# The high part of q and k: a bitwise AND instead of a product and two subtractions

## The chip, the cores and the metric

One core of a Trainium2 chip runs the whole program. The time is device microseconds of one execution, from the program's start to its end; several executions are compared by their median. The profiled execution is one more run, whose span (first to last instruction) and rows are read below.

## What is computed

The reference is one transformer layer on 4096 tokens of width 256, all in float32:

```python
x = x + attention(layernorm(x), W_qkv, W_out)       # 16 heads of 16, causal, ALiBi bias
x = x + moe(layernorm(x), gate_weight, e_bias, w1, w2, w3, shared_gate, shared_up, shared_down)
```

Inside the attention, `qkv = x @ W_qkv` is split into q, k and v, q is scaled by `hd ** -0.5`, and scores, softmax and the product with v follow. The mixture of experts routes each token to 8 of 64 experts by sigmoid scores and adds a shared expert.

## The kernel before

Four stages run one behind the other, each a block of its own with a barrier at its end: `project` (first layer norm, q, k and v), `attend_and_route` (attention, second layer norm, routing, shared expert), `experts`, and `add_up`. Only `project` is touched.

`project` takes the tokens in NB = 8 blocks of 512. The order of work is written out by hand per engine, with semaphores between the engines; the blocks 2 to 5 run in a loop of two, the others are written out. For block b:

- VectorE first normalizes the block ahead, b + 1 (`normalize`: four `bn_stats`, four `bn_aggr`, `var_eps`, a reciprocal of ScalarE's root, four `xn`), then makes the high parts of block b, then copies v from PSUM to `vpad`.
- TensorE makes q and k of block b (MC = 4 parts m of 128 rows, two of q and two of k, each into a PSUM bank of its own, L519), then transposes `xn` of block b + 1 (L490), then makes v of block b (L527).
- ScalarE takes the root for block b + 1, evicts each bank m as `whole` (L562) and again, times 4097, as `lifted` (L563), then copies the transposed `xn_t` of block b + 1 (L549).
- GpSimd subtracts the high part from `whole` and gives the low part (L483).
- SyncE loads `xin` of block b + 2 (L455), stores each `parts[:, m]` (512 KB, L447) once its low part is done, and then stores `vpad` (1024 KB, L450).

Before attention, each q and k is so split into two float32 numbers, `parts[:, m, 0]` with the upper 12 bits of the significand and the remainder `parts[:, m, 1]`, whose products are summed in the scores. The high part is made by the product with 4097: `lifted = 4097 w`, `upper = lifted - w` (L598), `high = lifted - upper` (L601).

The bank of part m is free for the next block when `lifted_done` has counted (TensorE's wait ahead of L519); `whole[:, m]` is free when `low_done` has counted (ScalarE); `parts[:, m]` is free when `qk_stored[m]` has (VectorE's wait ahead of L601). At the end of the stage SyncE waits for all stores; the next stage begins with loads of constants, queries and keys.

Of the kernel before, what the change touches and what calls it, by code (L numbers as in the profile page):

```python
# [33 lines left out]
I32 = mybir.dt.int32  # L34
ACT = mybir.ActivationFunctionType
ALU = mybir.AluOpType
AX = mybir.AxisListType

P = 128
# [5 lines left out]
QB = 512  # L45
# [9 lines left out]
MAX_ROWS = HJ * PARTS  # L55
TOP_ROW = QK_ROWS + PARTS
ROWS = TOP_ROW + MAX_ROWS
LIFT = 4097.0
HIGH_BITS = -4096
VW = 32  # L60
MASKED = -1e30
# [290 lines left out]
def wait(eng, semaphore, value):  # L352

    if not isinstance(value, int) or value > 0:
        eng.wait_ge(semaphore, value)


def wait_apart(eng, semaphore, value, paced):


    wait(eng, semaphore, value)
    eng.sem_inc(paced, 1)


def project(nc, scope, sb, sem, x, w_qkv, gate_w, s_gate, s_up, s_down, c_ident, c_q_rows, c_k_rows,
            q_rows_d, k_rows_d, qk_d, v_d, pair, single, mix, misc, ident, g_t, sg_t, su_t, sd_t):

    MC = 2 * D // P
# [11 lines left out]
    xn = sb(scope, "xn", [P, 2, TB, D])  # L380
    xn_t = sb(scope, "xn_t", [P, 2, DC, QB])
    whole = sb(scope, "whole", [P, MC, QB])
    lifted = sb(scope, "lifted", [P, MC, QB])
    upper = sb(scope, "upper", [P, MC, QB])
    parts = sb(scope, "parts", [P, MC, PARTS, QB])
    vpad = sb(scope, "vpad", [P, 2, TB, H, VW])
    banks = [single[0], single[1], mix, misc]
# [14 lines left out]
    xt_copied = sem(scope, "xt_copied")  # L402
    qk_ready = sem(scope, "qk_ready")
    whole_done = sem(scope, "whole_done")
    lifted_done = sem(scope, "lifted_done")
    upper_done = sem(scope, "upper_done")
    high_done = sem(scope, "high_done")
    low_done = sem(scope, "low_done")
    rows_copied = sem(scope, "rows_copied")
# [6 lines left out]
    def blocks(eng, body):  # L416

        body(0, 0, 0)
        body(1, 1, 0)
        with eng.Fori(1, NB // 2 - 1) as r:  # L420
            for half in range(2):
                body(2 * r + half, half, r)
        body(NB - 2, 0, NB // 2 - 1)
        body(NB - 1, 1, NB // 2 - 1)

    def follows(b):

        return not isinstance(b, int) or b + 1 < NB

    with nc.Block() as block:  # L430
# [56 lines left out]
        @block.tensor  # L487
        def _(pe):
            def turn(dst, src, rows):
                return nc.tensor.transpose(dst, src, ident[0:rows, 0:rows])  # L490


            pe.wait_ge(weights_in, 16 * 6)
            for c in range(DC):
                turn(misc[:, c * E:(c + 1) * E], gate_n[:, c * P:(c + 1) * P], E)
                for f in range(FS // P):
                    turn(pair[0][:, 0, c * FS + f * P:c * FS + (f + 1) * P], sg_n[:, f, c * P:(c + 1) * P], P)
                    turn(pair[0][:, 1, c * FS + f * P:c * FS + (f + 1) * P], su_n[:, f, c * P:(c + 1) * P], P)
                    last = turn(pair[1][:, 0, f * D + c * P:f * D + (c + 1) * P], sd_n[:, c, f * P:(f + 1) * P], P)
            last.then_inc(turned, 1)  # L500
            pe.wait_ge(turned_out, 4)

            def turn_block(b, half):

                wait(pe, xn_done, TB * (b + 1))
                wait(pe, xt_copied, b)
                for n in range(TB):
                    for c in range(DC):
                        last = turn(pair[0][:, c, n * P:(n + 1) * P], xn[:, half, n, c * P:(c + 1) * P], P)
                last.then_inc(xt_ready, 1)  # L510

            turn_block(0, 0)

            def body(b, half, r):
                wait(pe, xt_copied, b + 1)
                for m in range(MC):
                    wait(pe, lifted_done, MC * (b - 1) + m + 1)
                    for c in range(DC):
                        last = nc.tensor.matmul(banks[m][:], wq[:, c, m * P:(m + 1) * P], xn_t[:, half, c, :],  # L519
                                                start=(c == 0), stop=(c == DC - 1))  # L520
                    last.then_inc(qk_ready, 1)
                if follows(b):
                    turn_block(b + 1, 1 - half)
                wait(pe, v_copied, b)
                for n in range(TB):
                    for c in range(DC):
                        last = nc.tensor.matmul(v_out[n], xn_t[:, half, c, n * P:(n + 1) * P],  # L527
                                                wq[:, c, 2 * D:3 * D], start=(c == 0), stop=(c == DC - 1))
                last.then_inc(v_ready, 1)

            blocks(pe, body)

        @block.scalar
        def _(act):
            act.wait_ge(turned, 1)
            nc.scalar.copy(g_t[:], misc[:, 0:DC * E].rearrange("p (c e) -> p c e", c=DC)).then_inc(turned_out, 1)
            nc.scalar.copy(sg_t[:], pair[0][:, 0, :].rearrange("p (c f) -> p c f", c=DC)).then_inc(turned_out, 1)
            nc.scalar.copy(su_t[:], pair[0][:, 1, :].rearrange("p (c f) -> p c f", c=DC)).then_inc(turned_out, 1)
            nc.scalar.copy(sd_t[:], pair[1][:, 0, :].rearrange("p (f d) -> p f d", d=D)).then_inc(turned_out, 1)

            def root_of(b):
                wait(act, var_eps_done, b + 1)
                wait(act, rstd_done, b)
                nc.scalar.activation(std[:], var_eps[:], ACT.Sqrt).then_inc(std_done, 1)

            def copy_turned(b, half):
                wait(act, xt_ready, b + 1)
                wait(act, v_ready, b - 1)
                nc.scalar.copy(xn_t[:, half], pair[0][:]).then_inc(xt_copied, 1)  # L549

            root_of(0)
            copy_turned(0, 0)

            def body(b, half, r):
                if follows(b):
                    root_of(b + 1)
                for m in range(MC):
                    wait(act, qk_ready, MC * b + m + 1)

                    wait(act, low_done, MC * (b - 1) + m + 1)  # L560
                    scale = HD ** -0.5 if m < MC // 2 else 1.0
                    nc.scalar.activation(whole[:, m], banks[m][:], ACT.Copy, scale=scale).then_inc(whole_done, 1)  # L562
                    nc.scalar.activation(lifted[:, m], banks[m][:], ACT.Copy, scale=LIFT * scale).then_inc(lifted_done, 1)  # L563
                if follows(b):
                    copy_turned(b + 1, 1 - half)

            blocks(act, body)

        @block.vector
        def _(dve):  # L570
            dve.wait_ge(vpad_set, 4)

            def normalize(b, half, r):
                wait(dve, x_in[half], 16 * r + 16)
                for n in range(TB):
                    nc.vector.bn_stats(stats[:, n, :], xin[:, half, n, :]).then_inc(stats_done, 1)
                for n in range(TB):
                    wait_apart(dve, stats_done, TB * b + n + 1, dve_paced)
                    nc.vector.bn_aggr(meanvar[:, n, :], stats[:, n, :]).then_inc(var_done, 1)
                wait(dve, var_done, TB * (b + 1))  # L580
                nc.vector.tensor_scalar_add(var_eps[:], meanvar[:, :, 1], EPS).then_inc(var_eps_done, 1)
                wait(dve, std_done, b + 1)
                nc.vector.reciprocal(rstd[:], std[:]).then_inc(rstd_done, 1)
                wait(dve, rstd_done, b + 1)
                wait(dve, xt_ready, b - 1)
                for n in range(TB):
                    nc.vector.tensor_scalar(xn[:, half, n, :], xin[:, half, n, :], meanvar[:, n, 0:1], rstd[:, n:n + 1],
                                            ALU.subtract, ALU.mult).then_inc(xn_done, 1)

            normalize(0, 0, 0)  # L590

            def body(b, half, r):
                if follows(b):
                    normalize(b + 1, 1 - half, r + half)
                for m in range(MC):
                    n = MC * b + m
                    wait(dve, lifted_done, n + 1)
                    nc.vector.tensor_tensor(upper[:, m], lifted[:, m], whole[:, m], ALU.subtract).then_inc(upper_done, 1)  # L598
                    wait(dve, upper_done, n + 1)
                    wait(dve, qk_stored[m], 16 * b)  # L600
                    nc.vector.tensor_tensor(parts[:, m, 0], lifted[:, m], upper[:, m], ALU.subtract).then_inc(high_done, 1)  # L601
                wait(dve, v_ready, b + 1)

                wait(dve, v_stored[half], 16 * r)
                nc.vector.tensor_copy(vpad[:, half, :, :, 0:HD],
                                      pair[1][:].rearrange("p a (n h w) -> p (a n) h w", h=H, w=HD)).then_inc(v_copied, 1)

            blocks(dve, body)


# [1121 lines left out]
```

## Time and profile before

| | us |
|---|---|
| median of 3 runs | 2548.7 |
| lowest and highest | 2538.67, 2557.96 |
| the profiled execution, its own time | 2546.55 |
| its span, first to last instruction | 2544.7 |

The mean clock that TensorE was granted over the span is 0.921 of full speed.

How to read the rows below. A row of the timeline gives the start in us, the time in us, the engine, the line of the kernel, the operation, the tile that it writes and those that it reads, shapes, a count, and in brackets the idle time before it with what ended it. Starts of an engine's neighbouring rows may overlap a little, because a row counts from issue to completion. A row of the windows gives, for each stretch, its length, the busy time of the five engine rows (PE is TensorE, PEld its weight loads, DVE is VectorE, ACT ScalarE, POOL GpSimd) with the instructions in brackets, TensorE's granted clock as a share of full speed, the busy share of the DMA engines, and GB/s. SPq is SyncE's queue issuing transfers.

### The profile page before, as it was taken

What the parts mean: (1) busy time and instruction counts of PE and PEld (TensorE: products, weight loads), DVE (VectorE), ACT (ScalarE), POOL (GpSimd) and SP (SyncE); (2) the same over time, 40 slices, a digit from 0 to 9 for tenths busy, and PEclk for the clock granted to TensorE, in tenths of its full rate; (3) what the DMA queues carried; (4) which work ended last, traced back from release to release, by engine and by line L of the source; (5) the groups of instructions that cost most, each with busy time, mean ns of one, the idle gap of its engine ahead of it and who ended that gap; (6) DMA issues with size and microseconds to landing.
All of it is one profiled execution on the core that took longest, in us unless ns stands there. A gap on an engine that the chain in (4) does not pass through costs nothing. (4 is left out here: it accounts for less than half of the span.)

```text
span 2544.7 us, 39775 instructions
## 1 busy us (share of the span) xinstructions
PE 2169.6 (85%) x14238; PEld 1118.2 (44%) x14238; DVE 1741.1 (68%) x3484; ACT 1311.3 (52%) x1736; POOL 612.2 (24%) x579
## 2 busy tenths in 40 slices
PE   7827999999999999999999999998989884498881
PEld 4413444344344444444434444444444453476771
DVE  6929888987888878887787778777756444132332
ACT  3300666776666666666666666665554431133330
POOL 3500111112000023000500050041050517466662
PEclk9955899999999999999999999999998877699996
DMA  5771344445222233222322132132121201499997
GB/s 195 281 162 43 110 127 124 125 132 168 57 60 60 59 99 100 60 61 57 93 64 60 54 90 61 50 89 53 50 68 51 61 6 28 130 224 206 208 203 224
DMA packets 248628, 264.21 MB, mean 104 GB/s; under 512 B 39610, under 2 KB 189796, under 8 KB 248360
## 3 DMA queue, kind: packets, MB, share of 16 engines
q1 hardware_dynamic: 206952, 200.25, 28.1%
q0 software_dynamic: 38288, 54.87, 9.4%
q10 hardware_dynamic: 3216, 6.82, 1.1%
q8 instruction: 106, 1.74, 0.3%
q14 instruction: 66, 0.54, 0.1%
HBM read 174.98 MB, written 119.47 MB: 116 GB/s over the span
## 5 line engine op out<-in xcount | busy, mean ns | idle before, releaser
L1225 DVE TENSOR_REDUCE maxima<-ring 128x1 f32<-128x512 f32 (+3 forms) x2176 | 1285.4, 638 | 370.2 <-PE ring L886 197.3
L1078 ACT ACTIVATE probs<-pair 128x1024 f32<-128x1024 f32 (+3 forms) x1152 | 1044.9, 954 | 378.3 <-PE pair L915 279.4
L886 PE MATMUL ring<-keys,queries 50*128 50x512 f32 (+3 forms) x2176 | 759.7, 462 | 47.8 <-DVE maxima L1225 25.4
L886 PEld LDWEIGHTS ring<-keys,queries 50*128 50x128 f32 x2176 | 321.9, 189 | 651.0 <-DVE maxima L1225 503.0
L939 PE MATMUL mix<-probs,vals 128*32 128x512 f32 (+3 forms) x4608 | 585.0, 580 | 17.0 <-ACT mixed L1099 17.0
L915 PE MATMUL pair<-queries,keys 58*128 58x512 f32 (+3 forms) x2304 | 546.0, 430 | 30.8 <-ACT probs L1078 13.8
L915 PEld LDWEIGHTS pair<-queries,keys 58*128 58x128 f32 x2304 | 282.5, 190 | 126.5 <-issue 34.3
L1211 POOL DMA_INDIRECT slots<-rows,index x256 | 250.2, 977 | 156.9 <-DVE index L1428 80.8
L1197 POOL TENSOR_TENSOR total_in<-total,chosen 128x64 f32<-128x64 f32 x8 | 2.8, 353 | 1000.7 <-DVE chosen L1391 1000.7
L1670 POOL DMA_INDIRECT acc<-ye,slot_n x128 | 197.3, 1541 | 121.3 <-ACT ye L1614 89.3
L939 PEld LDWEIGHTS mix<-probs,vals 128*32 128x32 f32 x4608 | 91.3, 108 | 149.0 <-issue 102.2
L1170 POOL DMA_DIRECT2D slots<-empty x64 | 46.8, 731 | 375.3 <-PE pair L915 240.3
L1614 ACT ACTIVATE ye<-ring,slot_n 128x256 f32<-128x256 f32 x128 | 53.7, 471 | 146.7 <-DMA acc<-ye,slot_n 131.0
L1088 ACT COPY top_out<-pair 8x512 f32<-8x512 f32 x32 | 18.4, 575 | 212.5 <-PE pair L949 212.5
L1635 DVE COPY slot_t<-pair 128x512 f32<-128x512 f32 x64 | 44.3, 692 | 120.3 <-PE pair L1559 120.3
L1569 PE MATMUL ring<-slot_t,w_t 128*128 128x256 f32 x512 | 124.3, 387 | 0.2 <-DVE xhid L1645 0.2
L1645 DVE TENSOR_TENSOR xhid<-ring,xsilu 128x256 f32<-128x256 f32 x64 | 27.2, 425 | 122.9 <-ACT xsilu L1606 122.9
L886 PE MATMUL pair<-keys,queries 50*128 50x512 f32 (+3 forms) x128 | 49.5, 769 | 70.7 <-DMA bias<-in_L_ffn_e_bias 50.4
L1579 PE MATMUL ring<-w_t,xhid 128*128 128x256 f32 x256 | 71.9, 405 | 41.4 <-ACT ye L1614 41.3
L1452 DVE TENSOR_REDUCE maxima<-pair 128x2 f32<-128x1024 f32 (+3 forms) x64 | 69.7, 1167 | 48.7 <-PE pair L891 48.4
L1569 PEld LDWEIGHTS ring<-slot_t,w_t 128*128 128x128 f32 x512 | 95.0, 196 | 11.4 <-issue 0.5
L891 PE MATMUL ring<-eye,masks 64*128 64x64 bf16 x992 | 91.6, 203 | 0.0
(162 smaller groups left out, 1758.2 us busy)
## 6 DMA issues: line engine op xcount, KB each, us to landing
keys<-qk_parts SPq DMA_DIRECT2D x864, 64.0 KB, 2.4
vals<-v_padded SPq DMA_DIRECT2D x144, 256.0 KB, 2.8
w_n<-in_L_ffn_w SPq DMA_DIRECT2D x192, 128.0 KB, 3.7
slots<-empty POOLq DMA_DIRECT2D x64, 324.0 KB, 3.2
slot_n<-slots SPq DMA_DIRECT2D x64, 324.0 KB, 4.7
qk_parts<-parts SPq DMA_DIRECT2D x32, 512.0 KB, 2.8
queries<-qk_parts SPq DMA_DIRECT2D x192, 64.0 KB
v_padded<-vpad SPq DMA_DIRECT2D x8, 1024.0 KB, 5.8
```

What stands on the lines that cost most here:

```text
L886: last = nc.tensor.matmul(into[:, 0:QB - hidden], queries[rows, u % QUERIES_KEPT, l, n * P:(n + 1) * P], keys[rows, u % 2, l, key_slot(u, ...
L891: last = nc.tensor.matmul(into[:, c * HALF:(c + 1) * HALF], masks[half:half + HALF, c, :], eye[half:half + HALF, :], start=False, stop=Tru ...
L915: last = nc.tensor.matmul(into[:, a, 0:n], keys[rows, u % 2, l, first:first + P], queries[rows, u % QUERIES_KEPT, l, 0:n], start=True, sto ...
L939: last = nc.tensor.matmul(mix[VW * j:VW * (j + 1), 0:n], vals[:, at, k % TB, VW * j:VW * (j + 1)], probs[:, i % PROBS, j, 0:n], start=(i = ...
L1078: nc.scalar.activation(probs[:, i % PROBS, 2 * l:2 * l + 2, 0:n], pair_of(("scores", u, i, l))[:, :, 0:n], ACT.Exp).then_inc(pair_taken, 1)
L1211: nc.gpsimd.indirect_dma_start(slots_d, bass.IndirectOffsetOnAxis(ap=index8[:, n, k:k + 1], axis=0), rows[:, b % 2, n, :], None, bounds_ch ...
L1225: nc.vector.tensor_reduce(maxima[:, n, j:j + 1, r], tile_bank(v, t)[:, 0:QB - hidden], AX.X, ALU.max).then_inc(tiles_maxed, 1)
L1452: nc.vector.tensor_reduce(maxima[:, n, j:j + 2, r], pair[t // 2 % 2][:, :, 0:QB - hidden], AX.X, ALU.max).then_inc(tiles_maxed, 2)
L1569: last = nc.tensor.matmul(single[0][:, k * CAP:(k + 1) * CAP], w13_t[:, two, k, c, :], slot_t[:, two, c, :], start=(c == 0), stop=(c == DC ...
L1579: last = nc.tensor.matmul(single[1][:, s * D:(s + 1) * D], hid[:, two, s * P:(s + 1) * P], w2_t[:, n % W2_KEPT, :], start=True, stop=True)
L1614: nc.scalar.activation(ye[:, n % 2, s, :], single[1][:, s * D:(s + 1) * D], ACT.Copy, scale=slot_n[:, n, s, bass.ds(W_COL + e, 1)]).then_i ...
L1670: nc.gpsimd.indirect_dma_start(acc_d[a], bass.IndirectOffsetOnAxis(ap=slot_n[:, n, s, ID_COL:ID_COL + 1].bitcast(I32), axis=0), ye[:, n % ...
```

## The change

The high part is made from `whole` directly: VectorE reads its bits as integers and clears the lowest 12 (`HIGH_BITS` = -4096). ScalarE's second eviction, `lifted`, and VectorE's `upper` go, with their tiles and semaphores. TensorE's wait for a free bank and VectorE's wait for its input are now on `whole_done`. The high part is cut off where it was rounded before; the low part is still the exact remainder.

```diff
-LIFT = 4097.0
 HIGH_BITS = -4096
@@ project: tiles and semaphores
     whole = sb(scope, "whole", [P, MC, QB])
-    lifted = sb(scope, "lifted", [P, MC, QB])
-    upper = sb(scope, "upper", [P, MC, QB])
     whole_done = sem(scope, "whole_done")
-    lifted_done = sem(scope, "lifted_done")
-    upper_done = sem(scope, "upper_done")
@@ TensorE
                 for m in range(MC):
-                    wait(pe, lifted_done, MC * (b - 1) + m + 1)
+                    wait(pe, whole_done, MC * (b - 1) + m + 1)
@@ ScalarE
                     nc.scalar.activation(whole[:, m], banks[m][:], ACT.Copy, scale=scale).then_inc(whole_done, 1)
-                    nc.scalar.activation(lifted[:, m], banks[m][:], ACT.Copy, scale=LIFT * scale).then_inc(lifted_done, 1)
@@ VectorE
                     n = MC * b + m
-                    wait(dve, lifted_done, n + 1)
-                    nc.vector.tensor_tensor(upper[:, m], lifted[:, m], whole[:, m], ALU.subtract).then_inc(upper_done, 1)
-                    wait(dve, upper_done, n + 1)
+                    wait(dve, whole_done, n + 1)
                     wait(dve, qk_stored[m], 16 * b)
-                    nc.vector.tensor_tensor(parts[:, m, 0], lifted[:, m], upper[:, m], ALU.subtract).then_inc(high_done, 1)
+                    nc.vector.tensor_scalar(parts[:, m, 0].bitcast(I32), whole[:, m].bitcast(I32), HIGH_BITS, None,
+                                            ALU.bitwise_and).then_inc(high_done, 1)
```

## Rows read from the trace of the kernel before

**Rows 1.** The page's first part: busy time and share of the span.

```profile
PE 2169.6 (85%) x14238; PEld 1118.2 (44%) x14238; DVE 1741.1 (68%) x3484; ACT 1311.3 (52%) x1736; POOL 612.2 (24%) x579
```

**Rows 2.** Windows by stage: the projection's steady part, the loads, the attention loop.

```profile
36.26:132.50 96.24, 78.76 (x273) 46.93 (x271) 85.88 (x149) 35.00 (x68) 44.83 (x30) 0.97 0.78 279
132.50:172.56 40.06, 0.00 (x0) 0.00 (x0) 0.00 (x0) 0.00 (x0) 1.19 (x5) 0.50 0.88 153
...
244.00:2195.00 1951.00, 1763.28 (x12330) 818.81 (x12329) 1469.01 (x3037) 1155.72 (x1393) 362.00 (x405) 0.95 0.27 75
```

**Rows 3.** Windows of the projection, from one block's first q/k matmul to the next's.

```profile
59.22:72.31 13.09, 11.41 (x41) 6.83 (x40) 12.52 (x24) 5.13 (x10) 6.22 (x5) 1.00 0.80 277
...
98.59:111.69 13.10, 11.41 (x41) 6.83 (x40) 12.62 (x24) 5.01 (x10) 6.32 (x5) 1.00 0.67 252
...
36.26:47.46 11.20, 11.20 (x41) 6.91 (x40) 10.46 (x22) 5.12 (x10) 4.58 (x3) 1.00 0.83 283
```

**Rows 4.** Groups by line and shape, 36.26 to 132.5 us: busy us, mean ns.

```profile
L601 DVE TENSOR_TENSOR parts<-lifted,upper 128x512 f32<-128x512 f32 x29 | 41.0, 1412 | 1.4
...
L598 DVE TENSOR_TENSOR upper<-lifted,whole 128x512 f32<-128x512 f32 x28 | 19.2, 686 | 0.0
```

**Rows 5.** Timeline of VectorE in block 3.

```profile
62.95 1.21 DVE L605 COPY vpad<-pair 128x1024 f32<-128x1024 f32 x1
...
66.49 1.38 DVE L587 TENSOR_SCALAR xn<-xin,meanvar,rstd 128x256 f32<-128x256 f32 x4
...
68.60 0.69 DVE L601 TENSOR_TENSOR parts<-lifted,upper 128x512 f32<-128x512 f32 x1
69.21 0.68 DVE L598 TENSOR_TENSOR upper<-lifted,whole 128x512 f32<-128x512 f32 x1
69.93 1.65 DVE L601 TENSOR_TENSOR parts<-lifted,upper 128x512 f32<-128x512 f32 x1
```

**Rows 6.** Timeline of GpSimd in the same block.

```profile
69.37 1.66 POOL L483 TENSOR_TENSOR parts<-whole,parts 128x512 f32<-128x512 f32 x1 [4.99 <-DVE parts L601]
...
76.21 1.27 POOL L483 TENSOR_TENSOR parts<-whole,parts 128x512 f32<-128x512 f32 x1 [0.63 <-DVE parts L601]
```

**Rows 7.** Timeline of TensorE: one block's transposes, and the last v matmuls.

```profile
67.93 1.10 PE L490 MATMUL pair<-ident,xn 128*128 128x128 f32 x8 [1.68 <-DVE xn L587]
...
111.69 3.60 PE L519 MATMUL ring<-xn_t,wq 128*128 128x512 f32 x8
...
118.56 3.62 PE L527 MATMUL pair<-wq,xn_t 128*128 128x256 f32 x16
```

**Rows 8.** Timeline of SyncE's queue: the load of a later block.

```profile
65.96 0.52 SPq L455 DMA_DIRECT2D xin<-in_L_attn_x  x1
```

**Rows 9.** Transfers, 59.22 to 111.69 us: GB/s in 40 slices; KB and us to landing.

```profile
GB/s 362 142 258 253 225 369 368 276 260 258 307 250 245 258 225 367 368 273 267 273 367 134 265 236 228 369 372 294 267 239 381 148 265 240 223 369 384 379 22 109
...
xin<-in_L_attn_x SPq DMA_DIRECT2D x3, 512.0 KB, 6.5
```

**Rows 10.** Timeline of the stage's end and the next stage's first load.

```profile
124.78 1.21 DVE L605 COPY vpad<-pair 128x1024 f32<-128x1024 f32 x1
...
126.77 0.40 SPq L450 DMA_DIRECT2D v_padded<-vpad  x1
...
132.50 0.37 SPq L784 DMA_DIRECT2D masks<-c_masks  x1
```

**Rows 11.** Groups by line and shape, VectorE, whole span: busy us, mean ns.

```profile
L1340 DVE TENSOR_TENSOR choice<-score,bias 128x256 f32<-128x256 f32 x8 | 3.3, 417 | 0.0
...
L1391 DVE TENSOR_SCALAR chosen<-struck 128x256 f32<-128x256 f32 x8 | 2.3, 285 | 0.1
```

**Rows 12.** One line's instructions: shortest, median, longest ns; first and last start.

```profile
L1236 DVE TENSOR_SCALAR top_parts<-top x32: 174/176/439, 244.8 to 2064.9; 128x16 int32<-128x16 int32 x32
```

**Rows 13.** Windows in the attention loop's beginning: TensorE's clock.

```profile
250.00:260.00 10.00, 10.00 (x74) 6.51 (x72) 6.42 (x16) 5.13 (x6) 0.95 (x1) 0.50 0.12 38
...
275.00:280.00 5.00, 4.93 (x31) 1.70 (x25) 3.62 (x7) 2.73 (x4) 0.73 (x1) 0.88 0.24 87
```

## Prediction

> **What bounds the kernel now.** I read the page's busy shares first. Over the whole span TensorE is the busiest engine, with VectorE behind it [rows 1]. That average mixes stages, so the next view was the busy times by stage. The change touches only `project`, which ends where the next stage issues its first load, at 132.50 us. From the second block's q/k matmuls, 36.26 us, to that point VectorE is busy 85.88 of 96.24 us, TensorE 78.76, ScalarE 35.00 [rows 2]. The 40 us behind it hold transfers and no arithmetic. The attention loop follows, about 1950 us with TensorE busy for 90%. So the change works in about 4% of the time, and the rest can only follow earlier or later.
>
> Inside the stage I cut the time at the starts of the q/k matmuls, block by block [rows 3]. Blocks 3 to 6 take 13.1 us each (four such rows, the first and last shown). VectorE is busy 12.5 to 12.6 of them, TensorE 11.4, ScalarE 5.1. The second block takes 11.20 us, all of it TensorE. So the steady bound is VectorE, with TensorE 1.7 to 1.9 us behind. The timeline of TensorE says the same: its transposes of the next block wait 1.68 us for `xn` [rows 7].
>
> VectorE's own timeline gives the cycle [rows 5]: `vpad` copy at 62.95, normalization up to the end of `xn` at 66.49 + 1.38 = 67.87, then four pairs `upper`, `parts` until the next `vpad` copy, one block later at about 76.05. That is 4.92 us of work that stays and 8.26 us of the four pairs, 2.07 us a part.
>
> **What the change removes and adds.** For each part m it takes off one ScalarE copy (`lifted`), VectorE's `upper`, and VectorE's subtraction into `parts`; it adds one bitwise AND on VectorE.
>
> *ScalarE.* Four copies a block go. ScalarE is idle for 8 of 13 us [rows 3], so this is worth nothing by itself. TensorE's bank and VectorE's work come free one copy earlier, and TensorE isn't waiting for banks.
>
> *VectorE.* `upper` has a mean of 686 ns and the subtraction into `parts` 1412 ns [rows 4]. They are the same operation on the same shape, and the timeline tells why one costs double: the first `parts` after a pause takes 0.69 or less, while the one at 69.93 takes 1.65 [rows 5]. GpSimd's subtraction, issued at 69.37, takes 1.66 there and 1.27 for the last of a block, when VectorE copies from PSUM [rows 6]. At 69.21 + 0.68 = 69.89 `upper` ends; 1.27 of GpSimd bring us to about 71.1, and 0.55 later `parts` ends at 71.58. So these two engines take turns here, one whole instruction each.
>
> The AND is not in this trace at 128x512. Nearest rows: a VectorE tensor-scalar with a constant at 128x256 takes 285 ns, a tensor-tensor 417 ns [rows 11]. The latter grows to 686 at 128x512, 1.05 ns an element. At half of that the tensor-scalar would grow to 285 + 256 x 0.525 = 420 ns. The same AND on 16 integers takes 176 ns in the median [rows 12], no more than small operations of other kinds, so the integer view costs nothing extra that shows. Its price alone lies between 0.42 and 0.69 us; I take 0.42, as the row of the same form is the nearer.
>
> To this comes the turn-taking. A subtraction of GpSimd is 1.27 us. The first AND of a block finds GpSimd idle (it stood idle 4.99 us before the row at 69.37). The others may each wait for one: at worst 0.42 + 3 x (1.27 + 0.42) = 5.5 us a block, at best 4 x 0.42 = 1.7.
>
> That two engines exclude each other here rests on [rows 5, 6]. The Trainium skill, "SBUF — State Buffer", section "Who interferes with whom", has a rule that speaks against this change: a VectorE tensor-scalar in its fast two-port mode holds the port pair shared with GpSimd for the whole instruction, and whoever issues second is blocked. By that rule the worse figure, 5.5 us, would hold at once; without it the better, 1.7. The sum below comes out the same by either, and the rule bears on the first rival.
>
> *The new cycle.* VectorE then needs 4.92 + (1.7 to 5.5) = 6.6 to 10.4 us a block. TensorE needs 11.20 and becomes the bound. One must also see that its loop closes: after the v matmuls VectorE copies `vpad` and normalizes, 4.92 us, while TensorE runs q/k matmuls for 118.56 - 111.69 = 6.87 us [rows 3, 7]; so `xn` is there about 1.9 us early. The ANDs stand between `xn` and the next `vpad` copy, where TensorE transposes and makes v, 72.31 - 67.93 = 4.38 us [rows 3, 7]. Up to 4.38 + 1.95 = 6.3 us of them are hidden.
>
> *What is queued behind the waits.* VectorE's wait moves from `lifted_done` to `whole_done`, one copy sooner; behind it stand the other ANDs, `vpad` and the normalization. The AND keeps its wait for the store of the block before, issued about a period earlier. SyncE's load of `xin` goes out at 65.96 [rows 8], behind the store of v. It lands 6.5 us later [rows 9] and is wanted by the normalization after the next `vpad` copy, 62.95 + 11.20 + 1.14 (a `vpad` copy, start to start) - 65.96 = 9.3 us later at the new period, so 2.8 us are left.
>
> *The sum.* From 36.26 to the last q/k start at 111.69 are six periods, 75.43 us. At 11.20 they are 67.2, a gain of 8.2; at TensorE's busy 11.41 [rows 3] they are 68.5, a gain of 7.0. At the end, TensorE's last v matmuls finish at 118.56 + 3.62 = 122.18 [rows 7], yet `vpad` is copied at 124.78 because VectorE is late, and v is stored at 126.77 since GpSimd and the fourth store come first [rows 10]. With VectorE early the copy starts about 0.1 after the matmuls, 2.5 us gained, and the store follows its end at once, 0.6 gained. In all 10.1 to 11.3 us; I take 11. What follows starts 11 us earlier and is not changed: the loads wait for the last store to land, 132.50. The profiled execution took 2546.6 us and would take 2535.6. It lies 2.2 us below the median of the runs shown, 2548.7, so the forecast for a median is about **2537 us**, 0.5% less.
>
> **The rivals.**
> 1. *VectorE stays the bound behind GpSimd.* Each AND runs at 0.69 us and is blocked by a subtraction with a handover of 0.1: 0.69 + 3 x 2.06 = 6.9 us, a period of 4.92 + 6.9 = 11.8, six of them 70.8, a gain of 4.6 + 3.1 = 7.7: 2541 us. If all four cost 2.06, nothing is gained: 2549. For: [rows 5, 6] show the turns. Against: TensorE's slack takes most of it. Chance 0.12.
> 2. *The transfers become late.* A block moves 4 x 512 + 1024 + 512 KB, 3.67 MB. In a full period the share of the DMA engines is 0.80 [rows 3], 10.5 us of work at full share, under 11.2, and short stretches show up to 384 GB/s [rows 9], 9.6 us. But 0.94 would be wanted on average, while no block here shows over 0.83. At 0.83 the period is 12.6: no gain there, 3 us at the end: 2546 us. Halfway, 2541. Chance 0.12.
> 3. *The clock takes some back.* TensorE's granted clock falls to its lower level, 1.2 GHz, after its work of this stage, and is back only in the stretch from 275 us on, though TensorE is busy without a gap from 250 [rows 2, 13]. Should it come back at the same time of day and not at the same place of the program, 11 us of work more run at half rate: 5.5 us lost, 2543 us. Against: everything between shifts alike. Chance 0.06.
> 4. *Slower.* The integer AND runs at twice the tensor-tensor's price, 1.38 us, and every one is blocked by GpSimd, 1.27 + 0.1: 2.75 us a part against 2.07. The period is 4.92 + 11.0 = 15.9; seven blocks lose 2.7 each, 19 us: 2568. It decides as soon as a part costs over 2.07 us. Against: the AND on 16 integers costs 176 ns [rows 12]. Chance 0.03.
>
> **How the numbers follow.** The forecast has 0.63, the rivals 0.33, and 0.04 is left for something outside the stage, half of it each way. The runs shown reach from 2538.7 to 2558.0, about 10 us to either side of the median, which is as much as the gain; the same scatter around 2537, and the rivals up to 2546, make 2524 to 2552. About 1% is what a measurement of this kernel can tell from no change, 25 us. All cases but rival 4's worst and the rest outside stay inside that: faster by over 1% 0.04, within 1% 0.92, slower by over 1% 0.04. The likeliest case's own range is 2527 to 2547.
>
> **What the profile after would show.** Right: blocks of 11.2 to 11.5 us between q/k starts with TensorE busy throughout, ANDs of about 0.42 us, some of them 1.3 to 1.7 behind GpSimd, VectorE idle 1 to 4 us a block, the first load of the next stage near 121.5 us. Wrong: blocks above 11.8 us; `vpad` copied more than 1 us after the last v matmul; TensorE waiting for `xn` or VectorE for a load; or a stage that is shorter while the rest of the span is longer, which would be rival 3 or something I don't see.

## The result

The changed kernel takes 2539.7 us in the median of 20 runs (2529.2 to 2560.0), beside 2552.9 us for the kernel before in runs on the same chips (2538.7 to 2570.2). The ratio is 0.995, with an interval of 0.9928 to 0.9972. That is 13 us less; the interval leaves a gain of 0.3 to 0.7%, small but not nothing. 2537 us had been forecast. The profiled execution took 2540.0 us, its span 2538.2.

The windows of the changed kernel, cut as in [rows 3] at the starts of the q/k matmuls, and the stage from the second block to the next stage's first load, as in [rows 2]:

```profile
36.20:47.39 11.19, 11.19 (x41) 6.91 (x40) 7.42 (x19) 3.38 (x6) 5.43 (x4) 1.00 0.80 272
...
69.78:80.98 11.20, 11.20 (x41) 6.91 (x40) 7.43 (x19) 3.48 (x6) 5.43 (x4) 1.00 0.97 338
...
92.18:103.37 11.19, 11.19 (x41) 6.91 (x40) 7.43 (x19) 3.39 (x6) 5.43 (x4) 1.00 0.77 289
36.20:120.03 83.83, 77.66 (x273) 47.33 (x271) 48.72 (x120) 23.02 (x40) 37.62 (x28) 0.99 0.87 310
```

Every block takes 11.2 us now and TensorE is busy in all of it. VectorE is busy 7.4 of 11.2 us, where it had 12.5 of 13.1. Over the stage its work falls from 85.88 to 48.72 us, while the stage gets only 12.4 us shorter, 83.83 against 96.24: the difference is VectorE's idle time now, behind TensorE.

The groups by line and shape, 36.2 to 120 us (busy us, mean ns), answer to [rows 4] and [rows 6]:

```profile
L478 POOL TENSOR_TENSOR parts<-whole,parts 128x512 f32<-128x512 f32 x28 | 37.6, 1368 | 40.7 <-DVE parts L593 40.7
...
L593 DVE TENSOR_SCALAR parts<-whole 128x512 int32<-128x512 int32 x28 | 19.2, 704 | 8.9 <-ACT whole L557 8.9
...
L598 DVE COPY vpad<-pair 128x1024 f32<-128x1024 f32 x8 | 9.8, 1224 | 22.1 <-PE pair L522 22.1
```

The mean AND is 704 ns, but the timeline of VectorE, as in [rows 5], shows how it is made up. The first two of a block take 0.75 us together, the third and fourth more:

```profile
73.62 1.38 DVE L581 TENSOR_SCALAR xn<-xin,meanvar,rstd 128x256 f32<-128x256 f32 x4
74.92 0.75 DVE L593 TENSOR_SCALAR parts<-whole 128x512 int32<-128x512 int32 x2
75.84 1.23 DVE L593 TENSOR_SCALAR parts<-whole 128x512 int32<-128x512 int32 x1 [0.17 <-ACT whole L557]
77.56 0.93 DVE L593 TENSOR_SCALAR parts<-whole 128x512 int32<-128x512 int32 x1 [0.49 <-ACT whole L557]
81.18 1.22 DVE L598 COPY vpad<-pair 128x1024 f32<-128x1024 f32 x1 [2.69 <-PE pair L522]
```

The third and fourth had waited for `whole`, by the brackets, and then met GpSimd's subtraction of an earlier part. The `vpad` copy now waits 2.69 us for TensorE's v; VectorE waits for TensorE and no longer the other way.

The timeline of TensorE, as in [rows 7], and of the stage's end, as in [rows 10]:

```profile
76.65 1.04 PE L485 MATMUL pair<-ident,xn 128*128 128x128 f32 x8
...
103.37 3.60 PE L514 MATMUL ring<-xn_t,wq 128*128 128x512 f32 x8
...
110.24 3.62 PE L522 MATMUL pair<-wq,xn_t 128*128 128x256 f32 x16
```

```profile
113.89 1.22 DVE L598 COPY vpad<-pair 128x1024 f32<-128x1024 f32 x1 [2.40 <-PE pair L522]
115.21 0.37 SPq L445 DMA_DIRECT2D v_padded<-vpad  x1
...
120.03 0.37 SPq L777 DMA_DIRECT2D masks<-c_masks  x1
```

The transposes have no wait in front of them. The last q/k matmuls start at 103.37 instead of 111.69, 8.3 us earlier; `vpad` 10.9, the last store 11.6, and the next stage's first load 12.5 us earlier. That is the whole gain. The stages behind it are the same code, and their lengths vary by as much from one profile to the next, experiments included (they are told below), in us from the first load of one stage to that of the next:

```
                    attention   experts
before                2058.6     315.2
after                 2060.1     320.3
after, once more      2063.7     316.2
scalar_copy_kept      2057.2     317.7
and_twice             2054.0     319.1
before_low_zero       2056.8     321.2
before_upper_ahead    2057.0     314.6
and_four              2064.5     317.4
and_four_paused       2060.4     321.5
```

(Each is the difference of two starts on SyncE's queue; for before: 132.5, 2191.1 and 2506.3.) So the profiled span of the changed kernel is only 6.5 us shorter than the one of before, while the first load is 12.5 us earlier: 1.5 us went in the attention and 5.1 in the experts. That is not the price of an earlier start: the experts took 321.5 us in the run whose first load was latest, at 143.35 (`and_four_paused`), and 314.6 in one with it at 124.73 (`before_upper_ahead`). For effects inside the projection the start of the first load is therefore the sharper measure, and it is used below.

### The profile page after: what moved, and what is told of

Read it like the earlier page. It is cut to its first block and busy times, and to the rows that moved or that the text cites. A ratio compares the mean times of both kernels' runs of the same rounds, so it can differ in the third digit from the quotient of the medians.

```text
span 2538.2 us, 39711 instructions
## 1 busy us (share of the span) xinstructions
PE 2168.8 (85%) x14238; PEld 1119.2 (44%) x14238; DVE 1697.3 (67%) x3452; ACT 1297.8 (51%) x1704; POOL 605.2 (24%) x579
## 5 line engine op out<-in xcount | busy, mean ns | idle before, releaser
L908 PE MATMUL pair<-queries,keys 58*128 58x512 f32 (+3 forms) x2304 | 544.8, 429 | 31.1 <-ACT probs L1071 13.1
```

What stands on the lines that cost most here:

```text
L908: last = nc.tensor.matmul(into[:, a, 0:n], keys[rows, u % 2, l, first:first + P], queries[rows, u % QUERIES_KEPT, l, 0:n], start=True, sto ...
```

## The experiments

**1. Is it GpSimd's turn that made the old high part dear?** The kernel before, with its product and both subtractions, and GpSimd reading nothing:

```diff
-                    wait(pool, high_done, MC * b + m + 1)
-                    nc.gpsimd.tensor_tensor(parts[:, m, 1], whole[:, m], parts[:, m, 0], ALU.subtract).then_inc(low_done, 1)
+                    wait_apart(pool, high_done, MC * b + m + 1, pool_paced)
+                    nc.gpsimd.memset(parts[:, m, 1], 0.0).then_inc(low_done, 1)
```

> The kernel before with its three steps kept, but GpSimd fills the low part with zeros instead of subtracting, so it reads nothing beside VectorE; the low part is left out. Theory (turn-taking made the old high part dear): the subtraction into parts falls from 1.41 us in the mean to about 0.7, VectorE needs 4.92 + 4 x 1.37 = 10.4 us a block, TensorE is the bound at 11.2 us a block, and the next stage's first load is issued near 121.5 us instead of 132.5. Rival (the number of VectorE instructions alone made it the bound, GpSimd is irrelevant): blocks of 13.1 us and a first load near 132.5.

The first load was issued at 120.17 us, and blocks took 11.2 us. The groups by line:

```profile
L601 DVE TENSOR_TENSOR parts<-lifted,upper 128x512 f32<-128x512 f32 x28 | 19.4, 692 | 1.4
L598 DVE TENSOR_TENSOR upper<-lifted,whole 128x512 f32<-128x512 f32 x28 | 19.2, 685 | 2.5 <-ACT lifted L563 2.5
...
L483 POOL MEMSET parts<- 128x512 f32 x28 | 14.7, 526 | 63.7 <-DVE parts L601 63.7
```

The subtraction into `parts` costs 692 ns instead of 1412 [rows 4]. The fill is shorter than the subtraction it stands for, but that alone isn't the reason: it falls beside `upper` (76.68 to 77.21 beside 76.44 to 77.13 in one block), and `upper` stays at 685 ns. The old arithmetic reaches the same 11.2 us, as soon as GpSimd fills instead of subtracting. 12.3 of the 12.5 us come that way, with no VectorE instruction removed.

**2. When does GpSimd get its turn?** The kernel before with all its arithmetic; only the order on VectorE differs:

```diff
                 for m in range(MC):
                     wait(dve, lifted_done, MC * b + m + 1)
                     nc.vector.tensor_tensor(upper[:, m], lifted[:, m], whole[:, m], ALU.subtract).then_inc(upper_done, 1)
-                    wait(dve, upper_done, n + 1)
-                    wait(dve, qk_stored[m], 16 * b)
-                    nc.vector.tensor_tensor(parts[:, m, 0], lifted[:, m], upper[:, m], ALU.subtract).then_inc(high_done, 1)
+                    if m:
+                        high_part(m - 1)        # the same two waits and the same subtraction
+                high_part(MC - 1)
```

> The kernel before, all arithmetic kept, with each upper issued ahead of the subtraction of the part before it, so that VectorE has no wait between two instructions until the last of a block. Theory (GpSimd gets its turn only in VectorE's pauses, and the old chain made one per part): the subtraction into parts takes 0.69 us for three of four parts, 4 x 1.37 + one turn of 1.27 = 6.3 to 6.8 us, 4.92 beside it, so 11.2 to 11.7 us a block and a first load of the next stage at 120 to 124 us. Rival (the two engines alternate whatever VectorE's waits): 13.1 us a block, first load near 132.5.

The first load was at 124.73 us, 7.8 earlier than before, with blocks of 11.19 to 11.50. First VectorE, then GpSimd, in one block:

```profile
78.43 0.68 DVE L598 TENSOR_TENSOR parts<-lifted,upper 128x512 f32<-128x512 f32 x1
79.03 0.69 DVE L602 TENSOR_TENSOR upper<-lifted,whole 128x512 f32<-128x512 f32 x1
79.63 0.69 DVE L598 TENSOR_TENSOR parts<-lifted,upper 128x512 f32<-128x512 f32 x1
80.23 0.69 DVE L602 TENSOR_TENSOR upper<-lifted,whole 128x512 f32<-128x512 f32 x1
80.83 1.29 DVE L598 TENSOR_TENSOR parts<-lifted,upper 128x512 f32<-128x512 f32 x2
```

```profile
79.19 4.06 POOL L483 TENSOR_TENSOR parts<-whole,parts 128x512 f32<-128x512 f32 x1 [4.45 <-DVE parts L598]
```

VectorE runs its eight operations one behind the other at 0.69 or less. GpSimd's subtraction, which takes 1.27 alone [rows 6], shows 4.06: it waits until VectorE is through. So the two engines need not alternate. In the old order `parts` waited for `upper` of the same part, and GpSimd got in once a part. The new order shuts it out in five of the eight blocks. In the three others VectorE had waited for `lifted` earlier in its row of operations (0.14 us in one of them), and GpSimd got a turn behind each part again, 1.65 us each while VectorE's row lasted, though the starts then leave no pause between VectorE's operations. The 4.7 us that are missing against the changed kernel's 120.03 lie mostly at the end: the last block is one of these three (VectorE waits 1.61 and 0.39 us for `lifted`), GpSimd comes between, and the store of v goes out at 118.85 instead of 115.21.

**3 and 4. How much slack has VectorE after the change?** The AND made two and four times a part:

```diff
+                    for extra in range(k - 1):          # k = 2, k = 4
+                        nc.vector.tensor_scalar(spare_high[:, extra, m].bitcast(I32), whole[:, m].bitcast(I32), HIGH_BITS,
+                                                None, ALU.bitwise_and)
                     nc.vector.tensor_scalar(parts[:, m, 0].bitcast(I32), whole[:, m].bitcast(I32), HIGH_BITS, None,
```

> The changed kernel with each AND made twice, the extra one into a spare tile. Theory (period = the larger of TensorE's 11.2 and 4.92 + VectorE's ANDs): eight ANDs of 0.38 to 0.42 us and at most three turns of GpSimd of 1.27 are 3.0 to 7.2 us, so 11.2 us a block if the turns hide, at most 12.1; first load at 120 to 127 us. Rival (VectorE or GpSimd is the bound already): four times 0.4 more in every block, 12.8 us, first load near 132.

> The changed kernel with each AND made four times. Theory: sixteen ANDs are 6.1 us, three turns of GpSimd up to 3.8, 4.92 beside them: 13.3 to 14.8 us a block with VectorE busy throughout and TensorE waiting 2 to 3.5 us for xn; first load at 133 to 144 us. Rival (something else, TensorE or the transfers, holds 11.2 whatever VectorE does): first load stays near 120.

With two, blocks of 11.2 us and a first load at 120.72: VectorE has room for four more ANDs a block, as expected. With four the expectation of 13.3 to 14.8 us a block missed: the first three blocks took 11.2, the following 11.6, 12.1 and 11.3, and the first load was at 126.88. VectorE and GpSimd with four ANDs a part:

```profile
73.03 1.41 DVE L571 BATCH_NORM_STATS2 stats<-xin 128x6 f32<-128x256 f32 x4 [1.45 <-DMA xin<-in_L_attn_x]
...
77.13 1.09 DVE L595 TENSOR_SCALAR spare_high<-whole 128x512 int32<-128x512 int32 x3
78.14 0.42 DVE L597 TENSOR_SCALAR parts<-whole 128x512 int32<-128x512 int32 x1
78.47 1.09 DVE L595 TENSOR_SCALAR spare_high<-whole 128x512 int32<-128x512 int32 x3
```

```profile
78.64 5.08 POOL L479 TENSOR_TENSOR parts<-whole,parts 128x512 f32<-128x512 f32 x1 [3.39 <-DVE parts L597]
```

In these blocks sixteen ANDs without a wait between them start every 0.34 us and none is blocked, so all sixteen are 5.4 us, not the 9.9 of the expectation. GpSimd pays: its first subtraction takes 5.08 us and ends at 83.72, 1.1 after the end of VectorE's last AND. The low parts are late, so is their store, and SyncE's next `xin` load stands behind it; VectorE then waits 1.45 us for `xin`, and less in the next two blocks.

That is the smaller part of the 6.9 us by which the first load is later than the changed kernel's. The last q/k matmuls start 1.6 us later (105.00 against 103.37), the last `vpad` copy 5.3 us later (119.17 against 113.89), so 3.7 us went in the last block and the rest in the stores behind it. In the last block VectorE waits 3.01 us for a store of the block before, and then the two engines do alternate:

```profile
110.07 1.61 DVE L595 TENSOR_SCALAR spare_high<-whole 128x512 int32<-128x512 int32 x3 [3.01 <-DMA qk_parts<-parts]
111.60 0.41 DVE L597 TENSOR_SCALAR parts<-whole 128x512 int32<-128x512 int32 x1
111.94 2.16 DVE L595 TENSOR_SCALAR spare_high<-whole 128x512 int32<-128x512 int32 x3
```

```profile
112.09 1.38 POOL L479 TENSOR_TENSOR parts<-whole,parts 128x512 f32<-128x512 f32 x1 [1.37 <-DVE parts L597]
```

The instructions and their order are the same, but GpSimd gets its turn behind each part, three ANDs take 2.16 us with it instead of 1.09, and the sixteen 9.1 (110.07 to 119.17). As in experiment 2, GpSimd is shut out in the blocks where VectorE hadn't waited since its normalization, and not where it had. Why an earlier wait makes this difference is not shown.

**5. The same four ANDs with a wait between them.**

```diff
                     for extra in range(3):
                         nc.vector.tensor_scalar(spare_high[:, extra, m].bitcast(I32), whole[:, m].bitcast(I32), HIGH_BITS,
-                                                None, ALU.bitwise_and)
+                                                None, ALU.bitwise_and).then_inc(spare_done, 1)
+                        wait(dve, spare_done, 3 * n + extra + 1)
```

> Four ANDs a part as in the run before, but each waits for the one ahead of it. Theory (a pause lets GpSimd in): ANDs of 0.42 with about 0.1 of pause are 16 x 0.5 = 8 us, with three to four turns of 1.27 12 to 13 us, 4.92 beside it: 16.5 to 18 us a block, VectorE the bound, first load at 155 to 170 us, against 126.9 without the pauses. Rival (pauses don't matter): 8 + 4.92 = 12.9 us a block, first load near 135.

VectorE, then GpSimd, then TensorE:

```profile
72.88 2.29 DVE L596 TENSOR_SCALAR spare_high<-whole 128x512 int32<-128x512 int32 x3
75.20 0.43 DVE L599 TENSOR_SCALAR parts<-whole 128x512 int32<-128x512 int32 x1
```

```profile
73.04 1.38 POOL L480 TENSOR_TENSOR parts<-whole,parts 128x512 f32<-128x512 f32 x1 [5.30 <-DVE parts L599]
```

```profile
85.93 1.09 PE L487 MATMUL pair<-ident,xn 128*128 128x128 f32 x8 [3.21 <-DVE xn L583]
```

The first load was at 143.35 us against 126.88 without the waits, and blocks took 14.6 us (71.29 to 85.93 between transposes). GpSimd's subtraction takes 1.38 and is served at once, three ANDs take 2.29 with it instead of 1.09, and TensorE waits 3.21 us for `xn`. The direction is the expected one, the size less than the 16.5 to 18 us: 16 ANDs with three turns were 9.7 us (71.15 to 80.87) and not 12 to 13. An AND with its pause takes 0.46 us from start to start, against 0.34 without, and only twelve of the sixteen have one; a turn of GpSimd lengthens the AND behind it from 0.42 to 1.37 us, so it costs 0.95 and not 1.27. In the steady blocks the same 16 instructions cost 5.4 or 9.7 us, by whether they wait for each other.

**6. Were ScalarE's copies worth anything?** The second copy is kept in the changed kernel, its output unused, and TensorE's bank is released by it:

```diff
+                    nc.scalar.activation(lifted[:, m], banks[m][:], ACT.Copy, scale=4097.0 * scale).then_inc(lifted_done, 1)
-                    wait(pe, whole_done, MC * (b - 1) + m + 1)
+                    wait(pe, lifted_done, MC * (b - 1) + m + 1)
```

> The changed kernel with ScalarE's second copy kept (its output isn't used) and TensorE's bank released by it as before. Theory (ScalarE's part was worth nothing): blocks of 11.20 us, first load within 0.5 us of 120.0. Rival (part of the gain came from ScalarE's four copies less or from banks that come free earlier): blocks over 11.4 us, first load at 122 us or later.

First load at 120.12 us, blocks of 11.2. ScalarE's four copies a block and the earlier release of the banks are worth nothing here.

**7. What is next behind TensorE?** Half of v's inner dimension is left out, so v is not the reference's:

```diff
-                    for c in range(DC):
-                        last = nc.tensor.matmul(v_out[n], xn_t[:, half, c, n * P:(n + 1) * P],
-                                                wq[:, c, 2 * D:3 * D], start=(c == 0), stop=(c == DC - 1))
+                    last = nc.tensor.matmul(v_out[n], xn_t[:, half, 0, n * P:(n + 1) * P],
+                                            wq[:, 0, 2 * D:3 * D], start=True, stop=True)
```

> The changed kernel with the second half of v's inner dimension left out, so TensorE has about 1.7 us less a block: 9.5. What is next? Theory (the transfers): their share was 0.92 to 0.97 of 11.2 us, so 10.4 to 10.8 us a block with a share near 1, VectorE waiting for xin or for a store; first load near 115 to 117. Rival (VectorE's loop): vpad, normalization, transposes and v are 4.92 + 0.93 + 1.75 = 7.6 us and allow TensorE's 9.5; first load near 108 to 110.

```profile
44.56:54.03 9.47, 9.47 (x33) 5.40 (x32) 7.43 (x19) 3.49 (x6) 5.36 (x5) 1.00 1.01 342
63.50:72.97 9.47, 9.47 (x33) 5.40 (x32) 7.42 (x19) 3.48 (x6) 5.34 (x5) 1.00 1.05 381
```

The windows of two blocks: 9.47 us, TensorE still busy in all of it, first load at 108.90. The transfers follow to 381 GB/s and a share of 1.05 (391 GB/s in the block behind these), so this theory missed and its rival held. VectorE begins to wait for `xin`, 0.32 us in the block at 74.72, so the transfers are near, but were not the bound.

**8 and 9. The changed kernel once more, and one with the constants loaded first.** TensorE stands idle for 40 us behind the projection [rows 2]. In the changed kernel, as in the one before, the load that its first matmul waits for last is `bias`, the seventh of the constants:

```profile
160.39 0.80 PE L879 MATMUL pair<-keys,queries 50*128 50x512 f32 x2 [46.53 <-DMA bias<-in_L_ffn_e_bias]
```

The seven loads are issued behind 48 loads of keys. They are moved ahead of them:

```diff
             load_queries(0)
+            sp.dma_start(wo[:], w_out.rearrange("(c p) n -> p c n", p=P)).then_inc(consts_in, 16)
+            ... # earlier, tri, slot_1, ids, spare, bias
             for r in range(n_chunks(0)):
                 load_keys(0, r)
-            sp.dma_start(wo[:], w_out.rearrange("(c p) n -> p c n", p=P)).then_inc(consts_in, 16)
-            ...
```

> The changed kernel once more, timed beside the next run. Theory: the stage ends at 120.0 us within 0.5, as that is fixed by TensorE; what differs from the first profile by several us lies in the attention and expert stages. The ratio to the kernel before is 0.995, 12 to 13 us. Rival (the 6 us by which the first profile fell short of the stage's gain are given back each time in the expert stage because of the change): the expert stage takes 320 us again, 5 more than before, and the gain is 6 us.

> The changed kernel, and in the next stage the seven loads of constants, for which TensorE waits, are issued ahead of the 48 loads of the first keys instead of behind them. Theory: the last constant lands near 138 us instead of 160, the first chunk of keys by 141, and the attention starts there: 19 us less than the changed kernel, about 2520 us, ratio to before near 0.987. Rival (the first scores then wait for each chunk of keys, or TensorE's clock comes back at the same time of day): VectorE's 71 us of leading maxima stretch by 10 us or more, and less than half of the 19 is left.

The changed kernel took 2538.5 us in the median of 12 runs, against 2552.5 before on the same chips, a ratio of 0.9938 (0.9914 to 0.9962); its first load was at 120.1 again, and its expert stage took 316.2 us, so the 5 us of the first profile are not given back each time. With the constants first it was 2526.5 us in the median of 6, 0.9904 of before (0.987 to 0.9937). The two intervals overlap; the medians lie 12 us apart, as do the starts of the attention. From its timeline:

```profile
131.84 1.12 SPq L830 DMA_DIRECT2D bias<-in_L_ffn_e_bias  x1
...
146.53 0.19 POOL L1158 COPY empty<-spare 128x2 int32<-128x2 int32 x1 [24.86 <-DMA bias<-in_L_ffn_e_bias]
148.31 0.80 PE L879 MATMUL pair<-keys,queries 50*128 50x512 f32 x2 [34.00 <-DMA keys<-qk_parts]
```

The attention starts at 148.31 instead of 160.39, 12 us earlier and not 19: `bias` was issued at 131.84 and landed 14.5 us later, where the changed kernel's lands in 7.5, and the first keys, for which the first matmul waits by its bracket, came 2 us behind it. Nothing of the 12 us is lost in the leading maxima, which take 70.7 us as before (71.4).

## Why the prediction was right, and which steps missed

*The bound.* Right: VectorE held the blocks at 13.1 us and TensorE stood at 11.2 behind it. TensorE is the bound now, with blocks of 11.19 and 11.20 [rows 3].

*The AND's price.* 0.42 us was taken from the row of the nearest form, and 0.42 to 0.43 was measured wherever nothing blocked it. The loop closes with room: `xn` is ready at 73.62 + 1.38 = 75.00, 1.65 us before the transposes at 76.65; 1.95 had been worked out.

*ScalarE.* Worth nothing, as said (experiment 6).

*The sum.* Six periods gave 8.3 us (8.2 forecast at 11.20), the `vpad` copy 2.6 more (2.5), the store of v 0.7 more (0.6). One term was missing: the last store landed 4.8 us after its issue and not 5.7 (115.21 to 120.03, against 126.77 to 132.50 [rows 10]), another 0.9. SyncE had finished issuing the store ahead of it 0.1 us before it in the kernel before (119.86 + 6.80 = 126.66), and 1.9 us before it now (107.78 + 5.52 = 113.30); whether this is the reason was not tested. So 12.5 us at the first load where 11 were forecast, and 13 in the median of the runs. The forecast of 2537 us stood on a median of 3 runs, 2548.7, where 20 runs of the kernel before gave 2552.9. The gain was larger than the sum and the base too low; that 2537 came so near to 2539.7 is partly luck.

*The turn-taking.* This step failed, though the sum came out by either of its ends. "These two engines take turns here, one whole instruction each" is what the rows of the kernel before show, but not what the engines do whenever both have work. In a row of operations in which VectorE hadn't waited, GpSimd waits to its end (experiments 2 and 4); where VectorE waits in between, GpSimd is served at the wait (experiment 5), and in the old chain the wait of `parts` for `upper` was there in every part. In the changed kernel the second AND of a block, which I let wait for GpSimd in the worst case, never does (0.42 in all eight blocks). In the six steady blocks the third and fourth do (1.23 and 0.93 us), after a wait for `whole`. So a block's four ANDs took 0.75 + 1.23 + 0.93 = 2.9 us, between the 1.7 and the 5.5 of the prediction. This rule has a limit that stays open: in the last block of experiment 4 and in three of experiment 2 one wait early in the row was enough to give GpSimd a turn behind every later part.

Rival 1 had 6.9 us for the high parts of a block. Four times the ANDs stayed below that in the steady blocks, 5.4, and exceeded it in the last, 9.1; the blocks lost time by the late low parts and the `xin` load behind them. The rule of the Trainium skill cited in the prediction ("SBUF — State Buffer", "Who interferes with whom": the second to issue fully blocks) agrees with the trace for a single pair of instructions: an AND of 0.42 us issued behind a subtraction of GpSimd took 1.23. For a row of VectorE's instructions the runs show more: a subtraction of 1.27 us took 4.06 and 5.08, as it was passed by VectorE's instructions that were issued after it.

*The transfers, rival 2.* Its ground was wrong: no block had shown a share over 0.83, and I took that as a sign of a limit. The four middle blocks run at 0.92 to 0.97 now, and those of experiment 7 at up to 1.05. The share followed the demand.

*The clock, rival 3.* Windows of the changed kernel, as in [rows 13]:

```profile
250.00:255.00 5.00, 5.00 (x36) 2.91 (x32) 3.33 (x6) 1.18 (x3) 0.79 (x1) 0.50 0.37 101
...
260.00:265.00 5.00, 4.93 (x28) 2.45 (x24) 3.47 (x6) 2.68 (x3) 0.47 (x1) 0.78 0.02 4
265.00:270.00 5.00, 4.92 (x32) 1.85 (x31) 4.56 (x8) 3.47 (x5) 0.32 (x2) 1.00 0.58 145
```

A mean of 0.78 between the levels 0.5 and 1.0 is a step at about 262.2 us; before it was 0.88 between 275 and 280, about 276.2. The clock came back 14 us earlier with the program, not at the same time of day. It doesn't follow the attention's start exactly: with the constants first the attention began another 12 us earlier, and the step is at 236.0 us, 26 earlier.

## What to carry to other kernels

Before counting the instructions of a slow group, compare one operation's price at different places of the timeline: 0.69 and 1.65 us for one shape said that half of it was another engine's time, and experiment 2 got 7.8 of the 12.5 us by order alone. A short wait between two VectorE operations can cost a whole GpSimd instruction; a row of them without waits can keep GpSimd out to its end, and then what hangs on GpSimd has to be looked at. An engine relieved is worth only what the next one allows: VectorE lost 37 us of work here, and the kernel 12 to 13.

## What had not been expected of the hardware

- Two engines that exclude each other need not alternate: a subtraction of GpSimd, 1.27 us alone, took 5.08 us beside sixteen VectorE instructions issued without a wait, and 1.38 beside the same sixteen with waits. It also took 1.38 in the last block without waits, where VectorE had waited 3.01 us ahead of the row.
- GpSimd's fill of 128x512, which reads nothing, cost VectorE's two-input subtraction nothing: 685 ns for `upper` beside it.
- ANDs on 128x512 integers take 0.42 us a row but start every 0.34 us when issued back to back.
- The transfers of a block followed to 391 GB/s, 342 to 391 in the blocks of experiment 7 from 44.56 to 91.91 us, where 252 to 283 had been the rate of a block [rows 3].
